# Weighted sums of gathered table rows: ScalarE scales two heads, VectorE adds all four in halves; look-up, inverse root and turns rewritten

## The chip, the cores and the metric

The kernel runs on one core of a Trainium2 chip. The metric is device time in microseconds of one execution, as the median of several. The core's engines run side by side and meet through semaphores: TensorE (PE in the profile, with its weight loads as PEld), VectorE (DVE), ScalarE (ACT), GpSimd (POOL) and SyncE (SP, which only issues transfers). Each engine executes its own stream strictly in the order in which it was written.

## What is computed

A small language-model tower over 32 x 128 tokens of width 64: an embedding built by a tree (with layer norms), self-attention of eight heads, a layer with a product-key memory, an RWKV-like layer, and a mixture of eight experts. The change touches the memory layer, and the layer norms everywhere. Cut to what matters:

```
scores, idx = top_k(sim, 16)                     # two lists of 16 keys out of 64, each head
index  = idx[0][:, None] + 64 * idx[1][None, :]
score  = scores[0][:, None] + scores[1][None, :]
final_scores, pk_idx = top_k(score, 16)
final_indices = take_along_axis(index, pk_idx)
w = softmax(final_scores)
k = einsum('bnhk,bnhkd->bnhd', w, keys_table[ind])    # 16 rows per token and head, weighted and summed
v = einsum('bnhk,bnhkd->bnhd', w, values_table[ind])
...
layer_norm(x) = (x - mean) * rsqrt(var + 1e-5) * gamma + beta
```

## The kernel before, in words

**Stages.** First the tree of embeddings (0 to about 240 us), then a software pipeline over 32 batches of 128 tokens (main loop, about 320 to 3500 us), then the experts, and at the end a gather of their rows, which VectorE multiplies by `keep`, cleans of not-a-number and adds, in `YGROUPS` groups.

**The memory layer.** Four of the eight heads (`DH`) go over the whole table: TensorE takes 32 tiles of the table per batch with weights that ScalarE makes (`dense`, L1361 and L1354). The other four (`GH`) are gathered: for every batch GpSimd issues 4 x 16 indirect transfers (`gather`, L646), each of which brings one table row of 128 floats for each of the 128 tokens into `got[:, head, rank, :]`, part of the buffer `mem`. The row numbers come from `row_now`, which VectorE writes at `COMMIT` (L1053) at the end of `candidates`. `mix` (L951 to L971) multiplies each gathered row by its weight in `w_now` and adds it to `kv_got` (in the buffer `early`): 16 instructions of 128 elements for each head, each waiting for the one before, 64 per batch. After head h is mixed (`got_mixed`), its slots may be filled for the next batch.

**Order.** All engines but SP and POOL build their stream with `weave`: every stage is a generator that yields the turn (0 to 31, the tiles of `dense`) at which it wants to go on, and in one turn the stages go round, one step each. So the constants at the top (`HN`, `LISTS`, `CANDS`, `COMMIT`, `MIXES` ...) place the work of a batch in the in-order streams. In iteration b, the streams hold the tiles and `mix` of batch b, `candidates` and `describe` of batch b+1, `pre` (first attention, `sim`, top-16 lists) of b+2, `tail` (second attention, RWKV) of b-1 and `gate` of b-2.

**GpSimd's order** per batch is: wait for `row_now`; for each head wait for `got_mixed` of the batch before, then 16 gathers. Nothing else is on that queue but one scatter (L629) before head 3.

```
for h in range(GH):
    if h == 0:
        pool.wait_ge(rows_ready, b + 1)
    pool.wait_ge(got_mixed, b * GH + (h + 1 - GH))
    for k in range(TOPK):
        pool.indirect_dma_start(out=got[:, h, k, :], ..., in_=t["kv_table"],
                                in_offset=...row_now[:, q, c:c + 1]...).then_inc(gathered[h], 16)
```

**Other places.** `look_up` (L873) turns places in the candidate list into table rows: a comparison of 1024 elements (L870, L890), a product with a table (L881, L892), and a reduction over the innermost axis of 16 (L883, L894). `inverse_root` (L679) makes 1/sqrt by a bit trick and three Newton steps.

Of the kernel before, what the change touches and what calls it, by code (L numbers as in the profile page):

```python
# [47 lines left out]
YGROUPS = 8  # L48
# [7 lines left out]
SHIFT = 2.0 ** 26  # L56
# [3 lines left out]
HN, Q, S, PEAK, SCALE, PT, ATT, EMBED, XT, SIM = 0, 3, 4, 5, 6, 7, 8, 8, 10, 11  # L60
LISTS = (13, 14, 18, 18, 18, 19, 19, 19, 19, 19, 22, 23, 23, 26, 26, 28, 28, 28, 29, 30)
CANDS = (0, 1, 2, 2, 2, 3, 4, 5, 5, 5, 5, 7, 7, 7, 8, 8, 9, 11, 11, 12, 15, 16, 17)
WEIGHTS, COMMIT = 17, 20
TRAITS, W_EXP = 9, 11
SPREADS, HOTS, SUMS, MARGIN = (19, 20, 22), (21, 22, 24), (24, 26), 26
S1, PEAK1, SCALE1, P1T, ATT1, Q1, LN1, HK, KVR = 12, 12, 13, 15, 15, 18, 17, 18, 19
WKV, EXW, MIX_T, RO, LN2, H2, KK, SG, MERGE, XM, GATE = 21, 21, 23, 25, 25, 26, 27, 28, 29, 30, 31
LOGITS, GATE_EXP, PICK, CUM, SLOT, KV_OUT, VAL = 0, 0, 2, 2, 3, 4, 6
MIXES = (0, 5, 8, 23)
# [55 lines left out]
def tower(nc, t, out):  # L125
    ctx = ExitStack()
    with ctx:
# [279 lines left out]
        got_mixed, kv_gotT_psum, kv_ready = sem("got_mixed"), sem("kv_gotT_psum"), sem("kv_ready")  # L407
# [257 lines left out]
        def _(dve):  # L665
# [13 lines left out]
            def inverse_root(st, scratch, n):  # L679


                _, _, var, bits, root, square = scratch
# [3 lines left out]
                c = 1.0  # L686
                for _ in range(3):
# [5 lines left out]
                    yield from st.step(V.scalar_tensor_tensor(y, a, 3.0 * c * c, y, ALU.subtract, ALU.mult))  # L693
                    c = -2.0 * c * c * c
# [177 lines left out]
            def look_up(st, clock):  # L872
# [3 lines left out]
                by_rank = prod.rearrange("p (h k i) -> p h k i", h=GH, i=TOPK)  # L876
                listed = past.rearrange("p i (h k) -> p h k i", h=GH)
# [3 lines left out]
                yield from st.step(V.tensor_tensor(by_rank, listed, wsel[:, :, :].unsqueeze(2).to_broadcast([P, GH, TOPK, TOPK]), ALU.mult))  # L881
                yield next(clock)
                yield from st.step(V.tensor_reduce(rowf[:, :, :], by_rank, AX.X, ALU.add))  # L883
# [66 lines left out]
            def mix(b, q):  # L950

                st = Steps(dve, dve_mix)
                for g in range(GH):
                    for k in range(TOPK):
                        yield MIXES[g] + k // 2
                        if k == 0:
                            if g == 0:
                                dve.wait_ge(w_now_ready, b + 1)
                            dve.wait_ge(gathered[g], b * 256 + 256)
                            if g == 0 and not (isinstance(b, int) and b < 2):  # L960
                                dve.wait_ge(kv_gotT_psum, b - 1)
                            i = V.tensor_scalar(kv_got[:, q, g, :], got[:, g, 0, :], w_now[:, g, 0:1], None, ALU.mult)
                        else:
                            st.settle()
                            i = V.scalar_tensor_tensor(kv_got[:, q, g, :], got[:, g, k, :], w_now[:, g, k:k + 1], kv_got[:, q, g, :], ALU.mult, ALU.add)  # L965
                        if k < TOPK - 1:
                            st.inc(i)
                            yield
                        else:
                            i.then_inc(got_mixed, 1)  # L970
                st.restart()  # L971
# [935 lines left out]
```

## Time and profile before

| | us |
|---|---|
| median of 3 executions | 3674.01 (3672.84 to 3678.53) |
| the profiled execution | 3675.39 |
| its span (first to last instruction) | 3673.7 |
| busy in the span: PE / DVE / ACT / POOL | 3156 / 3016 / 1910 / 2300 |
| start of batch 0's, 2's and 31's `mix` weights copy (L1062) | 334.5 / 532.2 / 3390.4 |
| last instruction of the main loop's gathers begins | 3444.20 |

The page gives busy time by engine, the span in slices, the chain of work that ended last, and groups of instructions. For an in-order engine what matters is which wait ends last in the stage at hand, so the rows below are taken mostly from the steady part, 1000 to 3000 us, and from one batch, 2114 to 2214 us. The last gather above is the last row of GpSimd's instructions up to 3445 us.

### The profile page before, as it was taken

The page shows a single profiled execution, that of the slowest core. Times are in us where ns is not written, and L with a number is a line of the kernel's source. Part 1 is how long each engine was busy: PE and PEld are TensorE (multiplying, and loading weights), DVE is VectorE, ACT ScalarE, POOL GpSimd, SP SyncE. Part 2 cuts the span into 40 slices and gives each one's busy share as a digit, 9 for nine tenths or more (in the row PEclk, how much of TensorE's full clock was granted, in tenths as well). Part 3 has the DMA queues.
Part 4 walks back from the last instruction along what each step waited for, and adds up shares of the span by engine and source line. Part 5 has one row for each costly group of instructions (what it writes and reads, how often), then busy time and mean ns, then how long its engine had stood idle before and what let it go on. Part 6 is the DMA issues. An engine that isn't in the chain of part 4 may idle for free.

```text
span 3673.7 us, 74030 instructions
## 1 busy us (share of the span) xinstructions
PE 3156.2 (86%) x21070; PEld 2275.9 (62%) x21419; DVE 3015.5 (82%) x15074; ACT 1909.5 (52%) x4232; POOL 2300.3 (63%) x2411
## 2 busy tenths in 40 slices
PE   5635999999999999999999999999999999999864
PEld 4523666666666666666666666666666666666643
DVE  5757889889888888898889988988888888987423
ACT  1002655655665655565556556655555565665510
POOL 1033776767676776777676777767776777777303
PEclk9998999999999999999999999999999999999855
DMA  4111444444444444444444444444444444444312
GB/s 122 43 29 46 146 128 127 127 129 130 128 129 126 136 127 130 129 130 130 125 127 127 133 126 130 131 125 132 129 131 129 129 128 126 131 131 137 106 24 39
DMA packets 250089, 430.36 MB, mean 117 GB/s; under 512 B 81977, under 2 KB 83172, under 8 KB 248992
## 3 DMA queue, kind: packets, MB, share of 16 engines
q1 hardware_dynamic: 181152, 289.10, 26.0%
q0 software_dynamic: 68608, 137.08, 14.0%
q8 instruction: 181, 2.97, 0.3%
q14 instruction: 148, 1.21, 0.1%
HBM read 421.15 MB, written 5.24 MB: 116 GB/s over the span
## 4 chain that ended last, share of the span: by engine, by line
DVE 56%; PE 27%; issue 7%; POOL 5%; ACT 4%; DMA 1%; DVEq 0%; SPq 0%; POOLq 0%; ACTq 0%
DVE early L965 10%; PE psD L1699 8%; PE psF L1691 5%; POOL mem L646 4%; ACT prob L1290 2%; DVE topi L926 2%; DVE topi L910 2%; DVE mem L945 2%; DVE prob L852 2%; PE psB L1498 2%; DVE mem L940 2%; DVE top L920 2%; PE psF L1693 2%; DVE sim L914 2%; DVE top L904 1%
## 5 line engine op out<-in xcount | busy, mean ns | idle before, releaser
L646 POOL DMA_INDIRECT mem<-in_kv_table,row_now x2048 | 2146.3, 1048 | 676.3 <-issue 598.8
L1699 PE MATMUL psD<-mem,weight 128*128 128x128 f32 x8192 | 1157.0, 286 | 18.5 <-ACT weight L1361 16.8
L1699 PEld LDWEIGHTS psD<-mem,weight 128*128 128x128 f32 x8192 | 1056.2, 197 | 163.7 <-issue 51.2
L1361 ACT ACTIVATE weight<-psF 128x512 f32<-128x512 f32 x1024 | 620.3, 606 | 877.9 <-PE psF L1693 874.5
L1691 PE MATMUL psF<-mem,pick 128*128 128x512 bf16 x2729 | 779.9, 387 | 20.7 <-ACT weight L1361 4.4
L965 DVE SCALAR_TENSOR_TENSOR early<-mem,w_now,early 128x128 f32<-128x128 f32 x1920 | 667.6, 348 | 46.4
L1693 PE MATMUL psF<-mem,forbid_b 128*128 128x512 bf16 x1021 | 392.6, 384 | 1.7
L1691 PEld LDWEIGHTS psF<-mem,pick 128*128 128x128 bf16 x3072 | 304.7, 100 | 140.5 <-issue 9.3
L1354 ACT ACTIVATE mem<-psA,lowest 128x512 bf16<-128x512 f32 x512 | 354.9, 693 | 2.9 <-PE psH L1682 2.2
L1354 ACT ACTIVATE mem<-psH,lowest 128x512 bf16<-128x512 f32 x512 | 351.4, 686 | 0.0
L614 POOL TENSOR_TENSOR tick_pool<-ones 128x1 f32<-128x1 f32 x188 | 45.0, 239 | 329.4 <-DVE row_now L1053 229.2
L1682 PE MATMUL psH<-mem,pick 128*128 128x512 bf16 x512 | 197.8, 386 | 0.0
L1682 PE MATMUL psA<-mem,pick 128*128 128x512 bf16 x511 | 194.5, 381 | 0.9 <-ACT mem L1259 0.7
L1693 PEld LDWEIGHTS psF<-mem,forbid_b 128*128 128x128 bf16 x1024 | 101.8, 99 | 126.0 <-issue 8.4
L623 POOL DMA_INDIRECT hid<-root_table,x_ids x32 | 31.2, 976 | 230.0 <-DMA root_table<-mem 220.6
L1259 ACT ACTIVATE mem<-psB 128x512 bf16<-128x512 f32 x224 | 126.4, 597 | 85.9 <-PE psB L1654 48.4
L1586 PE MATMUL psB<-ident,hn 128*128 128x128 f32 x32 | 12.5, 390 | 105.6 <-DVE hn L714 105.6
L926 DVE FIND_INDEX8 topi<-top,sim 128x8 uint32<-128x64 f32 x512 | 101.7, 219 | 0.0
L910 DVE FIND_INDEX8 topi<-top,prob 128x8 uint32<-128x64 f32 x512 | 101.4, 217 | 0.0
L845 DVE TENSOR_REDUCE mx_pre<-psB 128x8 f32<-128x1024 f32 x32 | 39.2, 1225 | 75.5 <-PE psB L1596 75.5
L914 DVE MATCH_REPLACE8 sim<-top,prob 128x64 f32<-128x64 f32 x512 | 100.7, 209 | 0.0
L1771 PE MATMUL psE<-vo,prob1T 128*128 128x64 f32 x512 | 67.7, 288 | 35.6 <-ACT prob1T L1259 35.6
(389 smaller groups left out, 5378.1 us busy)
## 6 DMA issues: line engine op xcount, KB each, us to landing
mem<-in_kv_dense SPq DMA_DIRECT2D x1024, 256.0 KB
mem<-in_kv_table,row_now POOLq DMA_INDIRECT x2048
mem<-in_L_tok_leaf_ids SPq DMA_DIRECT2D x4, 2048.0 KB, 10.5
mem<-in_L_tok_op_ids SPq DMA_DIRECT2D x4, 896.0 KB, 9.6
slots_x<-hid SPq DMA_DIRECT2D x4, 320.0 KB, 4.2
ex_in<-slots_x SPq DMA_DIRECT2D x8, 160.0 KB, 2.8
slots_y<-mem SPq DMA_DIRECT2D x8, 160.0 KB, 2.2
mem<-in_L_ffn_w SPq DMA_DIRECT2D x16, 64.0 KB, 2.1
```

Source lines behind the costliest of these rows:

```text
L646: pool.indirect_dma_start(out=got[:, h, k, :], out_offset=None, in_=t["kv_table"], in_offset=bass.IndirectOffsetOnAxis(ap=row_now[:, q, c: ...
L910: st.inc(V.max_index(places[u][:, 0:8], best[:, u, 0:8], values[:, u, :]))
L914: st.inc(V.match_replace(rest[:, s, :], best[:, u, 0:8], values[:, u, :], NEG))
L926: st.inc(V.max_index(places[u][:, 8:16], best[:, u, 8:16], rest[:, s, :]))
L965: i = V.scalar_tensor_tensor(kv_got[:, q, g, :], got[:, g, k, :], w_now[:, g, k:k + 1], kv_got[:, q, g, :], ALU.mult, ALU.add)
L1259: A.activation(dst, src, ACT.Copy, scale=scale).then_inc(done, 1)
L1354: A.activation(penalty[:, a % RING, :], margin_banks[a % 2], ACT.Relu, scale=-1.0, bias=lowest[:, :]).then_inc(marked, 1)
L1361: A.activation(weight[:, a % RING, :], score_banks[a % 2], ACT.Exp).then_inc(weighed, 1)
L1682: T.matmul(margin_banks[a % 2], pairs_of(a), margin[:, q, :], start=True, stop=True).then_inc(mark_psum, 1)
L1691: T.matmul(score_banks[a % 2], pairs_of(a), score_parts[:, q * PARTS + part, :], start=(part == 0), stop=False)
L1693: T.matmul(score_banks[a % 2], forbid_b[:, :], penalty[:, a % RING, :], start=False, stop=True).then_inc(tile_psum, 1)
L1699: mm = T.matmul(psD[:, head(h)], weight[:, a % RING, head(h)], table[:, a % SLOTS_T, h, :], start=(a == 0 and h == 0), stop=(a == TILES - ...
```

## The change

1. `mix`: heads 0 and 2 are multiplied by their weights on ScalarE (new `scale_rows`, 16 instructions of 128 elements each, in place in `got`, four per turn from turns 0 and 8). Heads 1 and 3 are multiplied on VectorE in one instruction of 2048 elements. Then VectorE adds all four heads in halves: 1024, 512, 256 and 128 elements.
2. `look_up`: the product is laid out with the rank outermost, and the reduction becomes four additions (512, 256, 128, 64 elements).
3. `inverse_root`: two rounds instead of three, the second with one more instruction; one instruction fewer for one column, two fewer for more. In the tree it is run 12 times with several columns.
4. The turns are placed anew. Among them: `MIXES` from (0, 5, 8, 23) to (9, 12, 17, 30), `COMMIT` from 20 to 16, `HN` from 0 to 2, `CUM` on TensorE from 2 to 1, `P1T` from 15 to 14.
5. `YGROUPS` from 8 to 4.

```diff
-YGROUPS = 8
+YGROUPS = 4
...
-SHIFT = 2.0 ** 26
+SHIFT = (256.0 / 3.0) ** 2
...
-WEIGHTS, COMMIT = 17, 20
+WEIGHTS, COMMIT = 15, 16
...
-MIXES = (0, 5, 8, 23)
+MIXES = (9, 12, 17, 30)
+SCALED, SCALES = (0, 2), (0, 8)
...
-                for _ in range(3):
+                for last in (False, True):
...
+                    if last:
+                        yield from st.step(V.scalar_tensor_tensor(a, a, 40.0 / 3.0, a, ALU.subtract, ALU.mult))
+                        yield from st.step(V.scalar_tensor_tensor(y, a, 80.0, y, ALU.add, ALU.mult))
...
+                def picked(values, to):
+                    per_rank = values.rearrange("p h i -> p i h").unsqueeze(3).to_broadcast([P, TOPK, GH, TOPK])
+                    yield from st.step(V.tensor_tensor(by_rank, listed, per_rank, ALU.mult))
+                    yield next(clock)
+                    n = TOPK // 2
+                    while n > 1:
+                        yield from st.step(V.tensor_tensor(by_rank[:, 0:n], by_rank[:, 0:n], by_rank[:, n:2 * n], ALU.add))
+                        n //= 2
+                    yield from st.step(V.tensor_tensor(to, by_rank[:, 0], by_rank[:, 1], ALU.add))
...
-                            i = V.scalar_tensor_tensor(kv_got[:, q, g, :], got[:, g, k, :], w_now[:, g, k:k + 1], kv_got[:, q, g, :], ALU.mult, ALU.add)
...
+                    rows = got[:, g, :, :]
+                    if g in SCALED:
+                        dve.wait_ge(got_scaled, b * len(SCALED) + (SCALED.index(g) + 1))
+                    else:
+                        dve.wait_ge(w_now_ready, b + 1)
+                        dve.wait_ge(gathered[g], b * 256 + 256)
+                        yield from st.step(V.tensor_tensor(rows, rows, cast_cols(w_now[:, g, :], P), ALU.mult))
+                    n = TOPK // 2
+                    while n > 1:
+                        yield from st.step(V.tensor_tensor(rows[:, 0:n], rows[:, 0:n], rows[:, n:2 * n], ALU.add))
+                        n //= 2
...
+            def scale_rows(b):
+
+                for g, turn in zip(SCALED, SCALES):
+                    for k in range(TOPK):
+                        yield turn + k // 4
+                        if k == 0:
+                            act.wait_ge(w_now_ready, b + 1)
+                            act.wait_ge(gathered[g], b * 256 + 256)
+                        i = A.activation(got[:, g, k, :], got[:, g, k, :], ACT.Copy, scale=w_now[:, g, k:k + 1])
+                        yield
+                    i.then_inc(got_scaled, 1)
```

What this makes of the streams is seen at three places of the loop's body. First VectorE at turns 11 and 12 (the look-up's first product, the second attention's maximum L845 or L849). Before:

```order
L881 TENSOR_TENSOR hot<-hot,wsel 128x1024
L965 SCALAR_TENSOR_TENSOR early<-mem,w_now,early 128x128 [waits dve_mix,dve_cand]
L883 TENSOR_REDUCE rowf<-hot 128x64
L845 TENSOR_REDUCE mx_tail<-psB 128x8 [waits s1_psum]
L884 CAST low<-rowf 128x64 [waits dve_cand]
L846 TENSOR_SCALAR mx_tail<-mx_tail 128x8 [waits dve_tail]
```

Now:

```order
L885 TENSOR_TENSOR hot<-hot,wsel 128x1024 [waits dve_cand]
L970 REGISTER_ALU [waits dve_cand]
L971 ISA [waits w_now_ready]
L972 TENSOR_TENSOR mem<-mem,w_now 128x2048 [waits gathered1]
L889 TENSOR_TENSOR hot<-hot 128x512
L849 TENSOR_REDUCE mx_tail<-psB 128x8 [waits s1_psum]
L975 TENSOR_TENSOR mem<-mem 128x1024 [waits dve_mix]
L889 TENSOR_TENSOR hot<-hot 128x256 [waits dve_cand]
```

Single instructions of 2048 and 1024 elements stand where 128-element ones stood, and the product with 2048 elements is ahead of the maximum. Second, `COMMIT` on VectorE (the copy to `row_now`, for which GpSimd waits). Before:

```order
L699 TENSOR_TENSOR hk<-hk,vecs 128x64 [waits dve_tail]
L910 MAX_INDEX topi<-top,prob 128x8 [waits dve_pre]
L910 MAX_INDEX topi<-top,prob 128x8 x7
L914 MATCH_REPLACE sim<-top,prob 128x64 x8
L920 MAX top<-sim 128x8 [waits dve_pre]
L920 MAX top<-sim 128x8 x7
L926 MAX_INDEX topi<-top,sim 128x8 [waits dve_pre]
L926 MAX_INDEX topi<-top,sim 128x8 x7
L1052 ISA
L1053 CAST row_now<-rowf 128x64 [waits got_mixed]
```

Now:

```order
L1056 TENSOR_REDUCE wz<-w_next 128x8 [waits w_exp,dve_cand]
L1057 RECIPROCAL wz<-wz 128x8 [waits dve_cand]
L1058 TENSOR_TENSOR w_next<-w_next,wz 128x128 [waits dve_cand]
L1061 ISA [waits dve_cand]
L1062 CAST row_now<-rowf 128x64 [waits got_mixed]
L100 ISA [waits dve_cand]
L915 MAX top<-prob 128x8 x4
L968 REGISTER_ALU
L975 TENSOR_TENSOR mem<-mem 128x1024 [waits got_scaled]
L1085 ISA [waits att1_psum]
```

The copy to `row_now` now stands ahead of the second attention's norm (L1085 on) and of the top-16 instructions that stood before it. Third, ScalarE at turns 0 and 1 (`weight` is the exponential of a tile, `mem<-psA` its mask). Before:

```order
L1361 ACTIVATE weight<-psF 128x512 [waits tile_mixed]
L1429 ACTIVATE lg<-lg 128x8 [waits lg_shifted]
L1297 REGISTER_ALU
L1259 ACTIVATE hnT<-psB 128x128 [waits hnT_psum]
L1351 REGISTER_ALU
L1353 REGISTER_ALU [waits mark_psum]
L1354 ACTIVATE mem<-psA,lowest 128x512 [waits tile_psum]
```

Now:

```order
L1382 ACTIVATE weight<-psF 128x512 [waits tile_mixed]
L1309 REGISTER_ALU
L1310 ISA [waits w_now_ready]
L1311 ACTIVATE mem<-mem,w_now 128x128 [waits gathered0]
L1450 ACTIVATE lg<-lg 128x8 [waits lg_shifted]
L1372 REGISTER_ALU
L1374 REGISTER_ALU [waits mark_psum]
L1375 ACTIVATE mem<-psA,lowest 128x512 [waits tile_psum]
L1311 ACTIVATE mem<-mem,w_now 128x128 x3
```

Four scaling instructions stand in each of turns 0 to 3 and 8 to 11, and the first of a head waits for a gather with the tiles queued behind it.

## Rows read from the trace of the kernel before

**Rows 1.** Windows: length, busy us (count) by engine, PEclk, DMA share, GB/s

```profile
1000.00:2000.00 1000.00, 924.38 (x6146) 661.77 (x6256) 891.14 (x4540) 592.23 (x1321) 707.73 (x717) 0.97 0.44 129
2114.60:2118.50 3.90, 1.62 (x9) 0.74 (x8) 3.43 (x22) 2.79 (x8) 2.98 (x4) 1.00 0.44 129
2118.50:2123.30 4.80, 4.80 (x22) 3.56 (x23) 4.66 (x40) 0.86 (x3) 3.58 (x5) 0.64 0.45 115
```

**Rows 2.** Source lines L1062, L1053: durations min/median/max ns, first and last start

```profile
L1062 DVE COPY w_now<-w_next x20: 179/188/366, 1027.4 to 2904.5; 128x64 f32<-128x64 f32 x20
L1053 DVE CAST row_now<-rowf x32: 174/176/189, 319.3 to 3351.7; 128x64 int32<-128x64 f32 x32
```

**Rows 3.** Waits, 1000 to 3000 us: total us, times, longest us

```profile
POOL tick_pool L614 <- DVE row_now L1053: 127.0, 20, 8.5
PE psE L1786 <- DVE hk L699: 41.4, 21, 2.0
PE psB L1586 <- DVE hn L714: 38.8, 20, 2.3
DVE mx_pre L845 <- PE psB L1596: 42.1, 20, 2.1
```

**Rows 4.** Groups by line and shape, DVE, 1000 to 3000 us: busy us, mean ns | idle before

```profile
L965 DVE SCALAR_TENSOR_TENSOR early<-mem,w_now,early 128x128 f32<-128x128 f32 x1213 | 421.4, 347 | 28.8
L881 DVE TENSOR_TENSOR hot<-hot,wsel 128x1024 f32<-128x1024 bf16 x20 | 39.0, 1950 | 0.0
L852 DVE TENSOR_TENSOR prob<-prob,zs_tail 128x1024 f32<-128x1024 f32 x20 | 24.1, 1207 | 0.0
L883 DVE TENSOR_REDUCE rowf<-hot 128x64 f32<-128x1024 f32 x20 | 24.2, 1212 | 0.0
L689 DVE SCALAR_TENSOR_TENSOR tail_a<-tail_y,tail_v 128x1 f32<-128x1 f32 x123 | 27.0, 220 | 4.4
L1049 DVE TENSOR_TENSOR w_next<-w_next,wz 128x128 f32<-128x128 f32 x20 | 5.8, 292 | 0.0
```

**Rows 5.** ScalarE in order of time: start us, us, instruction

```profile
2115.73 1.15 ACT L1381 ACTIVATE kv_tok<-psD,wz_now 128x128 f32<-128x128 f32 x4
2116.72 0.63 ACT L1361 ACTIVATE weight<-psF 128x512 f32<-128x512 f32 x1
```

**Rows 6.** GpSimd in order of time: start us, us, instruction [idle before]

```profile
497.28 0.23 POOL L614 TENSOR_TENSOR tick_pool<-ones 128x1 f32<-128x1 f32 x1 [1.03 <-DVE row_now L1053]
...
2147.86 0.24 POOL L614 TENSOR_TENSOR tick_pool<-ones 128x1 f32<-128x1 f32 x1
...
2153.72 1.92 POOL L646 DMA_INDIRECT mem<-in_kv_table,row_now  x1 [0.30 <-issue]
...
2159.69 0.94 POOL L646 DMA_INDIRECT mem<-in_kv_table,row_now  x1 [0.30 <-issue]
...
2163.43 1.75 POOL L646 DMA_INDIRECT mem<-in_kv_table,row_now  x1 [0.30 <-issue]
...
2181.00 0.22 POOL L614 TENSOR_TENSOR tick_pool<-ones 128x1 f32<-128x1 f32 x1 [7.28 <-DVE row_now L1053]
...
2185.45 3.28 POOL L646 DMA_INDIRECT mem<-in_kv_table,row_now  x1 [0.30 <-issue]
```

**Rows 7.** VectorE in order of time, the same stretch

```profile
2152.90 1.95 DVE L881 TENSOR_TENSOR hot<-hot,wsel 128x1024 f32<-128x1024 bf16 x1
...
2158.62 3.89 DVE L965 SCALAR_TENSOR_TENSOR early<-mem,w_now,early 128x128 f32<-128x128 f32 x10
...
2163.16 1.21 DVE L852 TENSOR_TENSOR prob<-prob,zs_tail 128x1024 f32<-128x1024 f32 x1
...
2185.63 2.27 DVE L940 TENSOR_TENSOR mem<-mem 128x4096 bf16<-128x4096 bf16 x1
```

**Rows 8.** Groups, POOL, 1000 to 3000 us: busy us, mean ns | idle before

```profile
L646 POOL DMA_INDIRECT mem<-in_kv_table,row_now x1298 | 1366.6, 1053 | 427.3 <-issue 377.0 <-POOL tick_pool L614 50.3
```

**Rows 9.** VectorE, the last group of the experts' rows

```profile
3667.18 0.43 DVE L1241 TENSOR_TENSOR mem<-mem,keep 128x256 f32<-128x256 f32 x1 [1.68 <-DMA mem<-slots_y,slot_g]
```

More of the change, by code:

```diff
@@ L55 @@
 MAGIC = float(0x5F3759DF)
-SHIFT = 2.0 ** 26
-HN, Q, S, PEAK, SCALE, PT, ATT, EMBED, XT, SIM = 0, 3, 4, 5, 6, 7, 8, 8, 10, 11
-LISTS = (13, 14, 18, 18, 18, 19, 19, 19, 19, 19, 22, 23, 23, 26, 26, 28, 28, 28, 29, 30)
-CANDS = (0, 1, 2, 2, 2, 3, 4, 5, 5, 5, 5, 7, 7, 7, 8, 8, 9, 11, 11, 12, 15, 16, 17)
-WEIGHTS, COMMIT = 17, 20
-TRAITS, W_EXP = 9, 11
-SPREADS, HOTS, SUMS, MARGIN = (19, 20, 22), (21, 22, 24), (24, 26), 26
-S1, PEAK1, SCALE1, P1T, ATT1, Q1, LN1, HK, KVR = 12, 12, 13, 15, 15, 18, 17, 18, 19
+SHIFT = (256.0 / 3.0) ** 2
+HN, Q, S, PEAK, SCALE, PT, ATT, EMBED, XT, SIM = 2, 3, 4, 5, 7, 7, 8, 8, 10, 11
+LISTS = (15, 16, 18, 18, 18, 18, 18, 18, 20, 20, 23, 23, 23, 26, 26, 26, 28, 28, 29, 30)
+CANDS = (2, 2, 3, 3, 3, 4, 4, 5, 5, 5, 6, 6, 6, 7, 8, 8, 9, 11, 11, 12, 13, 14, 15)
+WEIGHTS, COMMIT = 15, 16
+TRAITS, W_EXP = 13, 14
+SPREADS, HOTS, SUMS, MARGIN = (19, 21, 22), (21, 22, 24), (24, 26), 27
+S1, PEAK1, SCALE1, P1T, ATT1, Q1, LN1, HK, KVR = 12, 12, 13, 14, 15, 18, 17, 18, 19
 WKV, EXW, MIX_T, RO, LN2, H2, KK, SG, MERGE, XM, GATE = 21, 21, 23, 25, 25, 26, 27, 28, 29, 30, 31
-LOGITS, GATE_EXP, PICK, CUM, SLOT, KV_OUT, VAL = 0, 0, 2, 2, 3, 4, 6
-MIXES = (0, 5, 8, 23)
+LOGITS, GATE_EXP, PICK, CUM, SLOT, KV_OUT, VAL = 0, 0, 1, 1, 3, 4, 5
+MIXES = (9, 12, 17, 30)
+SCALED, SCALES = (0, 2), (0, 8)
 GOT_OUT = 3
@@ L880, in look_up @@
                 yield next(clock)
-                yield from st.step(V.tensor_tensor(by_rank, listed, wsel[:, :, :].unsqueeze(2).to_broadcast([P, GH, TOPK, TOPK]), ALU.mult))
-                yield next(clock)
-                yield from st.step(V.tensor_reduce(rowf[:, :, :], by_rank, AX.X, ALU.add))
+                yield from picked(wsel[:, :, :], rowf[:, :, :])
                 yield from st.step(V.tensor_copy(low[:, :, :], rowf[:, :, :]))
@@ L891, in look_up @@
                 yield next(clock)
-                yield from st.step(V.tensor_tensor(by_rank, listed, topf[:, 1, :, :].unsqueeze(2).to_broadcast([P, GH, TOPK, TOPK]), ALU.mult))
-                yield next(clock)
-                yield from st.step(V.tensor_reduce(low_f, by_rank, AX.X, ALU.add))
+                yield from picked(topf[:, 1, :, :], low_f)
                 yield from st.step(V.tensor_tensor(rowf[:, :, :], rowf[:, :, :], low_f, ALU.add))
@@ L953, in mix @@
                 for g in range(GH):
[L954 to L964, printed above, removed]
-                            i = V.scalar_tensor_tensor(kv_got[:, q, g, :], got[:, g, k, :], w_now[:, g, k:k + 1], kv_got[:, q, g, :], ALU.mult, ALU.add)
[L966 to L970, printed above, removed]
+                    yield MIXES[g]
+                    rows = got[:, g, :, :]
+                    if g in SCALED:
+                        dve.wait_ge(got_scaled, b * len(SCALED) + (SCALED.index(g) + 1))
+                    else:
+                        dve.wait_ge(w_now_ready, b + 1)
[5 more added lines that the diff above has]
+                        n //= 2
+                    if g == 0 and not (isinstance(b, int) and b < 2):
+                        dve.wait_ge(kv_gotT_psum, b - 1)
+                    V.tensor_tensor(kv_got[:, q, g, :], rows[:, 0], rows[:, 1], ALU.add).then_inc(got_mixed, 1)
                 st.restart()
@@ L1442, in batch @@
                 stages = [finish(b - 1, 1 - q)] if not isinstance(b, int) or b > 0 else []
-                stages += [dense(b, last)]
+                stages += [dense(b, last), scale_rows(b)]
                 if not isinstance(b, int) or b > 0:
```

10 lines of the change are left out of this document (4 added, 6 removed).

## The prediction

> **What bounds the kernel now.** I read the windows first [rows 1]. In the steady part no engine is full: of 1000 us, PE is busy 924, VectorE 891, GpSimd 708, ScalarE 592. One batch takes (2904.5 - 1027.4) / 19 = 98.8 us [rows 2]. The waits [rows 3] show two engines that wait for each other in turn: PE for VectorE at `hk` (2.0 us per batch) and `hn` (1.9 us), VectorE for PE at `mx_pre` (2.1 us). The idle time at `hn` costs PE more than itself: in the 4.8 us after it the granted clock is 0.64, and in the neighbouring stretch it is 1.00 [rows 1], so at the level of 1.2 GHz for most of that stretch. 36% of 4.8 is 1.7 us of PE's work.
>
> GpSimd looks idle, but its row in the table of busy time hides what its queue is worth. Between two of its gathers stand 0.30 us of issue [rows 6], which aren't counted as busy. It waits for work only once per batch, for `row_now`, 127.0 us in 20 batches [rows 3], 6.35 us each. So the gathers of a batch take 98.8 - 6.35 = 92.4 us of queue time. **That is the nearest wall behind VectorE**: a change that takes 9 us from VectorE can give at most 6.4 before GpSimd sets the pace, if the gathers stay as long as they are. They don't.
>
> **What makes a gather long.** Undisturbed it takes 0.94 us, so one starts every 1.25 us. [rows 6, 7] put beside each other: the gather at 2153.72 starts while VectorE's product L881 runs to 2154.85, and it ends at 2155.64, 0.79 us after it. The gather at 2163.43 ends 0.81 us after the L852 that ended at 2164.37. The gather at 2185.45, with L940 from 2185.63 to 2187.90, ends 0.83 us after it. So a gather whose first part falls into a long VectorE instruction with two tensor operands begins anew, in effect, 0.14 us before that instruction ends. Ten L965 of 0.35 us in a row delay nothing: the gather at 2159.69 takes 0.94. In the mean a gather takes 1053 ns [rows 8], so a batch loses 64 x 0.109 = 7.0 us.
>
> For an instruction of length L at a random moment the mean loss is L - 0.14 - 0.62 where L is over 1.25, and (L - 0.14)^2 / 2.5 below. For now that gives: L881 and L892 at 1.95, 1.19 each; two L852 at 1.21, 0.46 each; three comparisons at 0.12; and 2.33 as seen for L940: 6.0 of the 7.0. The estimate holds well enough.
>
> The Trainium skill (SBUF — State Buffer, "SBUF: two separate sides") says that VectorE and GpSimd share a pair of ports as an exclusive lock, taken by VectorE for a whole instruction if it has two SBUF inputs, against a GpSimd instruction that reads SBUF. The three long instructions agree with it. It doesn't ask for a long one: by it the 64 short L965 would lose 64 x 0.35^2 / 2.5 = 3.1 us per batch too, which the change would give back. The ten in a row lose nothing, so I don't count them; this case is in the first rival.
>
> **The change part by part**, per batch.
> - VectorE, `mix`: 64 instructions of 0.347 us [rows 4], 22.2 us, go. The new ones aren't in the trace. From 292 ns for 128 elements and 1207 for 1024 [rows 4] one element costs 1.02 ns; 2048 take 2.25 us, 512 take 0.68, 256 take 0.42. Two products and four times (1.21 + 0.68 + 0.42 + 0.29) are 14.9. Gain 7.3.
> - Look-up: the product falls from 1.95 towards 1.21, as it now reads and writes in order (bounds: unchanged, and 1.21), the reduction of 1.21 becomes 0.68 + 0.42 + 0.29 + 0.22 = 1.61. Twice: 6.3 to 5.6, gain 0.7, at the other bound a loss of 0.8. I take the gain, as L852 is f32, in order and broadcast in the same manner.
> - Inverse root: four norms of one column lose one instruction each, one norm of two columns loses two: 6 x 0.22 = 1.3 [rows 4]. In all VectorE has 9.3 us less of 88.
> - ScalarE gets 32 instructions. `kv_tok` is the same form out of PSUM: four from 2115.73 to the next start at 2116.72, 0.25 us each [rows 5]; so 8.0 us (bounds 0.25 and the 0.38 that one lasts alone: 8 to 12). Its busy time goes from 58.5 to about 67 of 97. All of it lies in turns 0 to 11, with two softmaxes in between. ScalarE runs up to two turns ahead of PE, which covers four instructions (1 us) per turn; where it doesn't, PE waits at S (turn 4) or at P1T. I put 1 us there, and it is covered as long as GpSimd is the slowest.
> - PE does the same work. `HN` two turns later takes away the wait for `hn` and its slow clock, 1.9 + 1.7 us. What is late next is `CUM`, now at turn 1 and behind `hn` on VectorE: up to 2.5 us. The product of 2048 elements stands behind `xm`, not ahead of it; the one at turn 12 stands ahead of the maximum L849, on which ScalarE's softmax waits: 2.25 us, part of it where VectorE used to wait.
> - GpSimd: two products lose 1.49 each, four adds of 1024 lose 0.46 each, four of 512 lose 0.12 each: 5.3. The look-up gives back 2 x 1.19 and takes 2 x (0.46 + 0.12 + 0.03): -1.2. L940 stands now in its worst place (2.33 seen, 1.51 in the mean): -0.4 as half of it. A queue that is never idle is hit more often: 7% more of 7, +0.5. Net +4.2, so **96.6 us per batch**. Bounds, as each hit depends on where in 1.25 us it falls: from 93.5 to 100.
> - `COMMIT` at turn 16 frees `row_now` from the 32 top-16 instructions ahead of it, so the 6.35 us of waiting go, and GpSimd stands in the way itself.
>
> So the rest of the kernel fits below 96.6: VectorE 78.8 busy and perhaps 10 of waits and gaps, PE 98.8 - 1.9 - 1.7 - part of the 2.0 at `hk` = some 94. GpSimd decides.
>
> **Where it doesn't help.** Gathers 0 and 1 already run without a pause: the second batch's `row_now` came at 497.28 with GpSimd waiting 1.03 [rows 6]. ScalarE now needs head 2's rows at turn 8. Three heads take 65.7 us from `row_now` (2181.00 less one batch to 2147.86 [rows 6, 2]), with the new losses and the landing some 70; turn 8 of 32 is 24 us. So batch 2 can start at 498 + 70 - 24 = 544 and not at 532.2: +12. Then 29 batches to the start of batch 31, which before took 3390.4 - 532.2 = 2858.2: now 29 x 96.6 = 2801.4, -56.8. The last batch is lighter, -3. The tree's norms lose 24 instructions of up to 0.22 us, 0 to 5.3, of which I take 2.5, and it is already in the 498. The end: fewer, larger groups. The last one starts at 3667.18 [rows 9] and has eleven instructions, each with 256 more elements at up to 0.26 us, so 0 to 2.9; +2. POOL's gathers there are about as free as before.
>
> Sum: 3675.4 (profiled) + 12 - 56.8 - 3 + 2 = 3629.6. The median of the runs is 1.4 below the profiled execution: **3628 us**. One microsecond per batch is 29 us of the whole.
>
> **The rivals.**
> - *GpSimd isn't hit as much as I count.* If the long instructions fall into favourable places of the 1.25 us, or the short L965 did cost something that goes, the batch takes what PE and VectorE need, about 94: 29 x 94 = 2726, then 3675 + 12 - 132 - 1 = 3554. For it: L852 is seen at a cost, but a comparison or a product at the right moment costs nothing. Against it: in steady operation the places repeat, and L940 hits the worst one in row after row of the trace.
> - *GpSimd is hit worse, and the kernel is slower.* The mechanism is the same, the place is `mix`: the two products and the first adds follow the end of a gather or another fixed event, and so always start just ahead of the next gather. Then the products lose 2.1 each and the adds of 1024 up to 1.1: 2 x 2.1 + 4 x 0.9 = 7.8 in place of 4.8, and the batch takes 99.6: 29 x 99.6 = 2888, 3675 + 12 + 30 - 1 - 1.4 = 3715. It decides from a net loss of 6.4 us per batch on.
> - *ScalarE takes back what VectorE gives.* Its 12 turns up to 11 hold 8 to 12 us more, and a late qT or prob1T stops PE, which then runs at the lower clock. At 4 us per batch on top of PE's 94 the batch takes 98: 29 x 98 = 2842, 3668. Against it: ScalarE is busy 592 of 1000 and waits for PE before most tiles.
>
> **How the numbers follow.** GpSimd at 95.5 to 97.7: 42%, likeliest. The first rival 25%, the second 20%, the third (with all that ends near no change) 13%. A measurement of this kernel can tell about 0.2%, 7 us, from no change. Faster: 0.42 + 0.25 = 0.67. Same: 0.13. Slower: 0.20. The range reaches to 93.7 us per batch below (3545) and 99.1 above (3700); the forecast's own range is 3597 to 3661.
>
> **What would show it.** GpSimd's wait for `row_now` near zero in the steady part. The mean gather at 64 x (x - 944) = 11 us, so x about 1115 ns. L972 near 2.25 us, L975's largest near 1.21, the look-up's product near 1.21. L1311 0.25 us apart. ScalarE waiting at L1311 for the third head's gather. VectorE's busy share down to 80 of 97. The prediction is wrong if GpSimd still waits for `row_now`, if PE and VectorE's waits for each other grow past their 6 us, or if gathers are as short as they are now.

## The result, and the profile after

| | before | after |
|---|---|---|
| median of 4 executions, us | 3674.44 | 3609.34 (3606.6 to 3612.18) |
| ratio, 95% interval | | 0.982 (0.980 to 0.984) |
| span of the profiled execution | 3673.7 | 3604.8 |
| start of batch 0 / 2 / 31 | 334.5 / 532.2 / 3390.4 | 334.0 / 541.9 / 3311.5 |

The kernel is faster by 1.8%, and the time is 19 us below the forecast. The span is 68.9 us shorter: batch 2 starts 9.7 us later, the 29 batches from there to batch 31 take 88.6 us less, and the rest takes 10.0 us more (293.3 instead of 283.3).

The views that answer to [rows 1 and 2], of the kernel after: windows, then the copies to `w_now` (a batch's start) and to `row_now`. One batch takes (2933.8 - 1022.5) / 20 = 95.57 us instead of 98.8.

```profile
1000.00:2000.00 1000.00, 940.41 (x6472) 673.34 (x6472) 867.40 (x4255) 698.89 (x1710) 753.23 (x744) 0.99 0.49 134
```

```profile
L1071 DVE COPY w_now<-w_next x21: 186/189/191, 1022.5 to 2933.8; 128x64 f32<-128x64 f32 x21
L1062 DVE CAST row_now<-rowf x32: 176/195/452, 313.0 to 3266.9; 128x64 int32<-128x64 f32 x32
```

Waits of the kernel after, 1000 to 3000 us (total us, times, longest us), GpSimd's, TensorE's, VectorE's and ScalarE's; they answer to [rows 3].

```profile
POOL tick_pool L615 <- DVE row_now L1062: 20.5, 12, 2.9
...
PE psB L1786 <- DVE prob L856: 53.1, 21, 2.6
PE psE L1830 <- DVE oh L1166: 31.9, 21, 1.9
PE psE L1807 <- DVE hk L703: 16.2, 21, 0.8
PE psD L1720 <- ACT kv_tok L1402: 13.8, 21, 0.7
...
DVE att L995 <- PE psB L1632: 87.5, 21, 4.2
DVE mx_pre L849 <- PE psB L1617: 46.8, 21, 2.5
...
ACT mem L1311 <- DMA mem<-in_kv_table,row_now: 27.8, 21, 2.1
```

The wait for `row_now` has nearly gone, as forecast. At `hn` TensorE no longer waits, at `hk` it waits 0.8 us instead of 2.0; in their place stand the second softmax (`prob`, 2.5 us per batch) and the gate (`oh`, 1.5). Smaller waits of before went too (for `prob1T` 1.1 us, for `xm` 0.75), and one for `kv_tok` came (0.7).

Groups by shape, 1000 to 3000 us (busy us, mean ns | idle before), which answer to [rows 4, 5, 8]:

```profile
L972 DVE TENSOR_TENSOR mem<-mem,w_now 128x2048 f32<-128x2048 f32 x42 | 96.1, 2289 | 3.6 <-DVE hot L885 2.2
L975 DVE TENSOR_TENSOR mem<-mem 128x1024 f32<-128x1024 f32 x84 | 101.8, 1212 | 0.0
L885 DVE TENSOR_TENSOR hot<-hot,wsel 128x1024 f32<-128x1024 bf16 x21 | 25.7, 1225 | 0.7
...
L1311 ACT ACTIVATE mem<-mem,w_now 128x128 f32<-128x128 f32 x672 | 232.9, 403 | 54.8 <-DMA mem<-in_kv_table,row_now 27.8 <-DVE w_now L1071 27.0
...
L647 POOL DMA_INDIRECT mem<-in_kv_table,row_now x1340 | 1440.9, 1075 | 441.0 <-issue 389.3 <-POOL tick_pool L615 51.7
```

VectorE's durations are as estimated. ScalarE's scaling instruction takes 0.40 us alone, and in a row one starts every 0.29 us, where the prediction had 0.25. The mean gather is 1075 ns, not the 1115 of the forecast. All this reads as if GpSimd now set the pace. The experiments show that it doesn't.

**Where in the batch the time went.** ScalarE's exponential of a tile (L1361, after L1382) runs once per turn, 32 times per batch. The distances between its starts, averaged over batches 10 to 27 and summed by turns, show where a batch spends its time (worked out from the traces; a column is the time that these turns take, and the rows below `after` are those of the experiments):

| us in turns | 30 to 0 | 1 to 5 | 6 to 12 | 13 to 16 | 17 to 25 | 26 to 29 | batch |
|---|---|---|---|---|---|---|---|
| before | 7.1 | 16.9 | 19.9 | 16.4 | 24.1 | 14.4 | 98.8 |
| after | 6.1 | 16.5 | 19.9 | 16.9 | 24.2 | 12.0 | 95.6 |
| turns | 7.1 | 15.3 | 20.1 | 18.5 | 23.9 | 14.1 | 99.0 |
| old_mix | 6.8 | 15.0 | 20.0 | 19.1 | 23.9 | 14.3 | 99.0 |
| mix3_23 | 6.1 | 14.7 | 19.7 | 16.4 | 24.5 | 17.7 | 99.0 |
| gathers60 | 6.1 | 16.5 | 19.7 | 17.0 | 24.3 | 12.0 | 95.6 |
| split | 6.1 | 18.4 | 19.7 | 18.4 | 24.2 | 12.1 | 98.8 |
| late_scale | 6.1 | 16.6 | 19.7 | 18.9 | 23.9 | 12.1 | 97.3 |
| early | 6.1 | 16.5 | 21.0 | 15.5 | 24.5 | 12.0 | 95.6 |
| best | 6.1 | 17.5 | 20.2 | 15.5 | 24.5 | 12.0 | 95.8 |

2.4 of the 3.2 us come from turns 26 to 29, where TensorE waits for `hk`, and 1.0 from turns 30 to 0. The lower clock is part of it: of the 27 spells at 1.2 GHz between 1000 and 3000 us before the change, 15 begin in turn 26, at the wait for `hk`, and 10 in turn 0, at the wait for `hn`; after it there is none in either place.

The same by TensorE's account, from the sum of its rows of waits and from the trace's records of the granted clock: before, 98.8 us per batch hold 7.1 us of waits and 2.4 us lost to spells at the lower level (1.2 GHz), 26 spells in 20 batches; after, 95.6 hold 5.7 and 0.85 (10 spells). What is left, 89.3 and 89.0 us, is TensorE's work. It is worked out as a remainder, so that the three add up proves nothing by itself; but the remainder stays between 88.6 and 89.3 us in all the runs below but one (commit20, 87.6), and the period moves with waits and clock. So of the 3.2 us gained 1.4 are waits and 1.5 are clock. What such a spell looks like, before the change, in windows of TensorE (busy, granted clock, DMA share, GB/s): 1.99 us of waiting for `hk`, then three microseconds at half clock.

```profile
2198.60:2201.60 3.00, 1.01 (x11) 1.00 0.27 81
2201.60:2204.60 3.00, 3.00 (x10) 0.50 0.44 131
```

### The profile page after: what moved, and what is told of

It is laid out like the page before. It is cut to its first block and busy times, and to the rows that moved or that the text cites. A ratio compares the mean times of both kernels' runs of the same rounds, so it can differ in the third digit from the quotient of the medians.

```text
span 3604.8 us, 73779 instructions
## 1 busy us (share of the span) xinstructions
PE 3125.4 (87%) x21419; PEld 2248.9 (62%) x21419; DVE 2834.2 (79%) x13532; ACT 2171.8 (60%) x5256; POOL 2374.8 (66%) x2411
## 3 DMA queue, kind: packets, MB, share of 16 engines
q0 software_dynamic: 68608, 137.08, 16.4%
q8 instruction: 181, 2.97, 0.4%
## 5 line engine op out<-in xcount | busy, mean ns | idle before, releaser
L647 POOL DMA_INDIRECT mem<-in_kv_table,row_now x2048 | 2201.2, 1075 | 675.8 <-issue 598.6
L1720 PE MATMUL psD<-mem,weight 128*128 128x128 f32 x8192 | 1131.7, 283 | 23.7 <-ACT kv_tok L1402 20.5
L1720 PEld LDWEIGHTS psD<-mem,weight 128*128 128x128 f32 x8192 | 1033.5, 194 | 168.2 <-issue 59.8
L1382 ACT ACTIVATE weight<-psF 128x512 f32<-128x512 f32 x1024 | 618.5, 604 | 585.0 <-PE psF L1714 582.0
L1712 PE MATMUL psF<-mem,pick 128*128 128x512 bf16 x3072 | 835.4, 381 | 0.0
L1311 ACT ACTIVATE mem<-mem,w_now 128x128 f32<-128x128 f32 x1024 | 354.9, 403 | 126.9 <-DMA mem<-in_kv_table,row_now 88.9
L975 DVE TENSOR_TENSOR mem<-mem 128x1024 f32<-128x1024 f32 (+2 forms) x384 | 297.3, 774 | 7.4 <-ACT mem L1311 5.2
L615 POOL TENSOR_TENSOR tick_pool<-ones 128x1 f32<-128x1 f32 x188 | 66.4, 353 | 183.2 <-DVE slot_s L1189 96.5
L972 DVE TENSOR_TENSOR mem<-mem,w_now 128x2048 f32<-128x2048 f32 x64 | 146.5, 2288 | 5.0 <-DVE hot L885 3.1
L1786 PE MATMUL psB<-ident,prob 128*128 128x128 f32 x256 | 48.1, 349 | 79.2 <-DVE prob L856 79.2
L849 DVE TENSOR_REDUCE mx_pre<-psB 128x8 f32<-128x1024 f32 x32 | 39.2, 1225 | 84.8 <-PE psB L1617 84.8
```

Source lines behind the costliest of these rows:

```text
L647: pool.indirect_dma_start(out=got[:, h, k, :], out_offset=None, in_=t["kv_table"], in_offset=bass.IndirectOffsetOnAxis(ap=row_now[:, q, c: ...
L972: yield from st.step(V.tensor_tensor(rows, rows, cast_cols(w_now[:, g, :], P), ALU.mult))
L975: yield from st.step(V.tensor_tensor(rows[:, 0:n], rows[:, 0:n], rows[:, n:2 * n], ALU.add))
L1311: i = A.activation(got[:, g, k, :], got[:, g, k, :], ACT.Copy, scale=w_now[:, g, k:k + 1])
L1382: A.activation(weight[:, a % RING, :], score_banks[a % 2], ACT.Exp).then_inc(weighed, 1)
L1712: T.matmul(score_banks[a % 2], pairs_of(a), score_parts[:, q * PARTS + part, :], start=(part == 0), stop=False)
```

## The experiments

Each edit is made to the kernel after, except where it says otherwise. Ratios are to the kernel before, measured again beside each run.

**gathers60: a shorter queue for GpSimd.**

```diff
-                    for k in range(TOPK):
+                    for k in range(TOPK if isinstance(b, int) and b == 0 else TOPK - 1):
```

(and the counts of landed gathers that VectorE and ScalarE wait for, to match)

> The changed kernel with 15 instead of 16 rows gathered per head from the second batch on (the sixteenth slot keeps an old row, so the memory layer's sums are not the reference's). That takes 4 gathers of 1.075 + 0.30 us from GpSimd's queue, 5.5 us per batch. If GpSimd's queue sets the period of 95.5 us (theory), the period falls by up to 5.5, to about 91 to 92, where PE's 90 us of work and its waits stop it, the wait for row_now comes back, and the kernel takes about 3490 to 3510 us. If PE and VectorE's waits for each other set it (rival) it stays at 95 and over, 3600 us.

3593.15 us, 0.978 (0.975 to 0.981). The kernel leaves out one row in sixteen per head. Its start of the batches, and its wait for `row_now`:

```profile
L1071 DVE COPY w_now<-w_next x21: 181/188/387, 1012.5 to 2923.5; 128x64 f32<-128x64 f32 x21
```

```profile
POOL tick_pool L615 <- DVE row_now L1062: 118.0, 21, 6.8
```

The period is (2923.5 - 1012.5) / 20 = 95.55 us, the same to 0.02. GpSimd simply waits 5.6 us per batch, as much as was taken from its queue. What the run gains lies outside the steady part: 10.0 us by the start of batch 7 (1012.5 for 1022.5), and most of the rest in the last batches. **GpSimd's queue did not set the period.** The theory fell.

**late_scale: head 2 scaled later.**

```diff
-SCALED, SCALES = (0, 2), (0, 8)
+SCALED, SCALES = (0, 2), (0, 11)
```

> The changed kernel with head 2 scaled by ScalarE from turn 11 instead of turn 8. Theory: the period is a loop, row_now, then the gathers of heads 0 to 2 (70 us), then ScalarE that waits for head 2 with the tiles behind it at turn 8, then 8 turns of 3 us to the next COMMIT, 95 us in all. Then the later turn takes 1.3 us of ScalarE's waiting away, the 1 us of waiting for row_now goes, the period is GpSimd's own 94.6, and batch 2 starts at about 533 instead of 542: 3570 us. Rival, GpSimd's queue alone: only the start gains, 3600 us. Second rival: the scaling lies in the turns of the second softmax (12, 13) and delays it; the period grows by 1 to 3 us.

3639.19 us, 0.990 (0.987 to 0.993), period 97.3. The second rival held: the 1.7 us more lie in turns 13 to 16 (18.9 instead of 16.9), where TensorE has a wait that the kernel after doesn't have, for the second softmax's transposed product, which ScalarE copies (0.7 us per batch), and the loss by the lower clock grows from 0.85 to 1.7 us.

```profile
PE psE L1792 <- ACT prob1T L1268: 14.3, 10, 1.4
```

**split: the product in four pieces, a step of the round each.**

```diff
-                        yield from st.step(V.tensor_tensor(rows, rows, cast_cols(w_now[:, g, :], P), ALU.mult))
+                        for k in range(0, TOPK, 4):
+                            st.inc(V.tensor_tensor(rows[:, k:k + 4], rows[:, k:k + 4], cast_cols(w_now[:, g, k:k + 4], P), ALU.mult))
+                            yield
+                        st.settle()
```

> The changed kernel with each product of 2048 elements as four of 512 (0.68 us each: VectorE has 2 x 0.45 us more). If long VectorE instructions lengthen the gathers by the rule of the prediction, the two products cost GpSimd 8 x 0.12 = 1.0 instead of 2.8 us per batch, the mean gather falls from 1075 to about 1047 ns and the period by up to 1.8 us, to 93.8: 3555 us. If the length of an instruction does not matter (every instruction with two tensor operands delays a gather that begins under it), the mean gather stays within 10 ns of 1075 and the time stays or grows by up to 0.9 us per batch.

3678.92 us, 1.001 (0.9995 to 1.0025).

```profile
L647 POOL DMA_INDIRECT mem<-in_kv_table,row_now x1297 | 1332.5, 1027 | 426.8 <-issue 376.7 <-POOL tick_pool L615 50.1
```

```profile
PE psB L1789 <- DVE prob L856: 63.0, 20, 3.2
PE psE L1833 <- DVE oh L1169: 38.0, 20, 2.3
```

The mean gather fell to 1027 ns, further than the 1047 expected, and still the whole gain of the change was gone: the period is 98.8. The pieces and the additions behind them spread through the work of the second softmax and of the gate, and TensorE waits there for 3.15 instead of 2.5 us and 1.9 instead of 1.5, with 3.2 us of clock lost per batch instead of 0.85. So GpSimd was relieved and TensorE hindered, and TensorE decided.

**ygroups8: eight groups at the end.** The groups' semaphores had been halved with their number; four of `gathered` are used again.

```diff
-YGROUPS = 4
+YGROUPS = 8
...
-                                        ...then_inc(y_gathered[b // YB], 16)
+                                        ...then_inc((y_gathered + gathered)[b // YB], 16)
```

> The changed kernel with the last stage in eight groups again. The stretch from the start of batch 31 to the end is 293.3 us, before the change 283.3. By the trace 5.6 of these 10 us lie ahead of the experts and 4.4 in the last stage (last gather +1.2, the work behind it +2.6, the last transfer +0.6). Theory: the stretch falls to 289, the kernel by 4.4 us to 3605. Rival: the gathers there are later for another reason and it falls by less than 1.

3599.93 us, 0.979 (0.977 to 0.982), the shortest but one of the kernels that compute everything. From the last group's last gather to the end it takes 8.3 us, as before the change, and 11.6 with four groups; the 32 gathers take 42.9 us from the first, with four groups 44.0, before 42.7. That is 4.3 us, as expected, though the gathers began 1.4 us later after batch 31's start, so that the stretch is 290.4 us. The other 3.8 us of the span lie ahead of batch 31, where nothing was changed.

**early: heads 0 and 1 mixed away from the second softmax.**

```diff
-MIXES = (9, 12, 17, 30)
+MIXES = (5, 9, 17, 30)
```

> The changed kernel with heads 0 and 1 mixed from turns 5 and 9 instead of 9 and 12, so that no product of 2048 elements (2.29 us) and no addition of 1024 (1.22 us, between the maximum and its scaling) stands at the second softmax of turn 12. Theory, new after the first runs: the period is TensorE's work (about 89 us) and its idle time (5.7) and what the lower clock costs (0.85), and the largest idle time is the wait for the second softmax's product, 53.1 us in 21 batches. Then that wait falls from 2.5 to about 1 us, the lower clock behind it goes, and the period falls to 93.3, or to 94.6 if GpSimd's queue is the next wall: 3545 to 3585 us. Rival: VectorE is as full before turn 12, the delay moves to the first softmax or to the embedding's sum (turns 6 to 8), and the period stays within 0.5 of 95.6.

3604.59 us, 0.981 (0.978 to 0.984), period 95.6. The rival held. Turns 13 to 16 fall by 1.4 us, and turns 6 to 12 take 1.1 more: head 0's additions now stand at the first softmax, and VectorE waits 1.9 us per batch ahead of them for ScalarE's scaling. TensorE's waits in this run:

```profile
PE psB L1786 <- DVE prob L856: 34.3, 21, 1.6
PE psE L1830 <- DVE oh L1166: 32.9, 21, 2.0
PE psB L1626 <- DVE prob L856: 27.4, 21, 1.5
PE psE L1807 <- DVE hk L703: 16.6, 21, 0.8
```

There is no spell at the lower clock in 20 batches here, although TensorE waits 6.3 us per batch, more than after the change: the 0.85 us of clock won go into 0.6 us more of waits and 0.3 more in the remainder. And GpSimd's queue is full (wait for `row_now` 3.5 us in all, mean gather 1091 ns).

**early60: both edits.** The edits of early and gathers60 together.

> Two edits at once: heads 0 and 1 mixed from turns 5 and 9 (run early), and 15 instead of 16 rows gathered per head (run gathers60; the sums of the memory layer are not the reference's). Each alone left the period at 95.6 us. Theory: the changed kernel stands between two walls of the same height, TensorE with its waits on one side and GpSimd's queue on the other, so only both together help. Then the period falls to 92 to 94 us, 3500 to 3550 us, GpSimd waits again for row_now, and TensorE's clock stays whole. Rival: TensorE and VectorE alone hold 95.6 in both, and the period stays there, 3585 us.

3597.35 us, 0.979 (0.977 to 0.981). The period is 95.9, and GpSimd waits 4.5 us per batch again.

```profile
POOL tick_pool L615 <- DVE row_now L1062: 94.9, 21, 6.4
```

So the two walls of equal height do not exist either: the rival held, TensorE and VectorE alone need 95.6 to 95.9 in this order.

**early_pieces: as early, the four pieces back to back in the product's place.**

```diff
+                        for k in range(0, TOPK, 4):
+                            st.inc(V.tensor_tensor(rows[:, k:k + 4], rows[:, k:k + 4], cast_cols(w_now[:, g, k:k + 4], P), ALU.mult))
+                        yield
+                        st.settle()
```

> Run early with each product of 2048 elements as four of 512, one right behind the other in the same place of the order (in run split other work stood between the pieces, also at the second softmax). VectorE has 0.45 us more per product. If GpSimd's queue is the wall in run early (its mean gather 1091 ns, no wait for row_now), and pieces cost it less than one long product, the mean gather falls to 1060 to 1070 ns and the period by 1 to 2 us to about 94, 3560 us. If pieces back to back hold a gather as one long instruction does, the mean gather stays at 1090 and the period at 95.6 or a little over. If the wall is TensorE and VectorE, the mean gather falls and the period stays.

3613.95 us, 0.984 (0.982 to 0.986), period 96.1: the mean gather fell to 1029 ns, GpSimd waits 3.9 us per batch, and the period is 0.5 us longer than in run early, as TensorE waits 6.7 instead of 6.3 us and three spells at the lower clock came back (0.26 us). The last case of the expectation held.

```profile
L647 POOL DMA_INDIRECT mem<-in_kv_table,row_now x1333 | 1371.6, 1029 | 438.2 <-issue 387.3 <-POOL tick_pool L615 50.9
```

**commit20: COMMIT back at turn 20.**

```diff
-WEIGHTS, COMMIT = 15, 16
+WEIGHTS, COMMIT = 15, 20
```

> The changed kernel with COMMIT back at turn 20. If the earlier COMMIT matters only by the 32 top-16 instructions ahead of the copy, with GpSimd's queue as the wall (the prediction's step), row_now comes some 12 us later and the period grows by up to 6. Theory now: the loop is row_now, 66 us of gathers for heads 0 to 2 and their landing, ScalarE at turn 8 of the next batch with the tiles behind it, and from there to COMMIT. From turn 20 to turn 8 are 20 turns, 60 us: ScalarE waits some 8 us for head 2 in each batch, and the period grows to 102 to 106 us, 3800 to 3900 us, with the lower clock behind each wait. Rival: the gathers have slack enough and the period stays within 1 us.

3867.36 us, 1.053 (1.050 to 1.055), period 103.8. The expected loop is there, with its row of ScalarE's waits, 10 us in each batch, and TensorE behind it (turns 6 to 12 take 28.7 us):

```profile
ACT mem L1311 <- DMA mem<-in_kv_table,row_now: 203.8, 20, 12.5
```

**mix3_23: head 3 mixed where it was.**

```diff
-MIXES = (9, 12, 17, 30)
+MIXES = (9, 12, 17, 23)
```

> The changed kernel with head 3 mixed from turn 23, where it was before the change, instead of 30. Theory: of the 3.2 us per batch that the change gained, most lies at turns 26 to 28 and 31, where VectorE's mix stood between the norms for which TensorE waits. Then TensorE's wait for hk grows from 0.8 towards the 2.0 us of before with a spell at the lower clock behind it, and the period comes back by 1.5 to 3, to 97 to 98.5: 3650 to 3690 us. Rival: five instructions of 4.9 us in all do not disturb as sixteen did, and the period stays within 0.5 of 95.6.

3695.46 us, 1.0055 (1.004 to 1.007), period 99.0, so slightly slower than the kernel before, and above the range that was expected. Turns 26 to 29 grow by 5.7 us, turns 1 to 5 shrink by 1.8, since the product of head 3 then isn't ahead of the gate. Two of TensorE's three longest waits are now those for the end of the RWKV part (`ysr`) and its norm (`hk`), where VectorE has the mix in between:

```profile
PE psE L1804 <- DVE ysr L1127: 58.2, 21, 2.8
PE psB L1786 <- DVE prob L856: 50.9, 20, 2.6
PE psE L1807 <- DVE hk L703: 41.4, 21, 2.0
```

**old_mix: the mix of before, all else changed** (64 instructions of 128 elements, `MIXES` (0, 5, 8, 23), nothing on ScalarE).

> The changed kernel with the mix of before: 64 instructions on VectorE from turns 0, 5, 8 and 23, none on ScalarE. Look-up, inverse root, turns and four groups at the end stay changed. If the gain comes from the mix (7.3 us less on VectorE and its last head out of the way of the norms), the period goes back to 98 to 99.5 and the time to 3670 to 3710 us. If it comes from the turns and the other parts, it stays at 95.6 to 96.5, 3600 to 3630 us.

3671.93 us, 0.999 (0.997 to 1.000), period 99.0. Without the new mix and its turns nothing is gained. Which part of the new mix matters was not separated: no run multiplies all four heads on VectorE and keeps the additions in halves, so what ScalarE's share is worth stays open.

**turns: the kernel before with the changed turns alone.**

```diff
-WEIGHTS, COMMIT = 17, 20
+WEIGHTS, COMMIT = 15, 16
...
-S1, PEAK1, SCALE1, P1T, ATT1, Q1, LN1, HK, KVR = 12, 12, 13, 15, 15, 18, 17, 18, 19
+S1, PEAK1, SCALE1, P1T, ATT1, Q1, LN1, HK, KVR = 12, 12, 13, 14, 15, 18, 17, 18, 19
```

(and the other turns of the change, but `MIXES`)

> The kernel before with the changed turns alone; its mix (and the mix's turns), look-up, inverse root and eight groups stay. TensorE's wait for hn (1.9 us) and the lower clock behind it should go, the wait for row_now fall from 6.35 us towards 0 without a gain, since GpSimd is not the wall. If turns alone carry the gain: 3610 us or less. If VectorE, at 88 us of work per batch with the look-up and the lists packed into fewer turns, is late elsewhere: 3660 to 3720 us.

3671.28 us, 0.999 (0.997 to 1.000), period 99.0. The wait for `hn` has gone (turns 1 to 5: 1.6 us less) and turns 13 to 16 take it back (2.1 more, a wait of 2.6 us for the second softmax in place of 1.1). GpSimd's wait for `row_now` did not fall with the earlier COMMIT but rose to 8.4 us per batch, with no effect: it was slack, not a cost. Beside old_mix it also shows that look-up, inverse root and four groups together change nothing that can be measured, as long as the old mix is there.

**best: what the runs suggested together.** Eight groups, and

```diff
-MIXES = (9, 12, 17, 30)
+MIXES = (8, 9, 17, 30)
```

with head 1's product in four pieces.

> The changed kernel with eight groups at the end (run ygroups8, -8 us), heads 0 and 1 mixed from turns 8 and 9 (the first addition of head 0 then stands right behind the first softmax's product and ahead of the sum att, where VectorE waits 4.2 us in each batch; nothing of mix is left at either softmax), and head 1's product in four pieces, back to back. Theory: TensorE's waits decide. The second softmax's stretch loses the 1.4 us per batch that it lost in run early, and the 1.2 us that run early lost at the first softmax do not come back, since its head 0 stood ahead of it at turn 5; GpSimd's queue is shorter by some 1.4 us than the 95.4 it had in run early. The period falls to 94.2, the kernel to 3555 to 3570 us. Rival: 5 us more of VectorE's work between turns 8 and 11 make the look-up or the maximum of turn 12 late, and the period stays within 0.5 of 95.6: 3590 to 3610 us.

3597.53 us, 0.980 (0.978 to 0.982), no different from ygroups8: the rival held. Turns 13 to 16 gave their 1.3 us, and turns 1 to 5 took 1.0 back. There TensorE's waits are longer by only 0.3 us than after the change, but ten spells at the lower clock in 20 batches now lie there; after the change they lay at the second softmax. The period is 95.8, not 94.2.

## Why the prediction was right in its result and wrong in its reason

The time lies within the range and near the forecast. By the forecast's own terms, from 3629.6: batch 2 starts 2.1 us earlier than worked out (541.9 against 544), 29 batches with the lighter last one take 28.8 us less (2769.6 against 2798.4), the end takes 8 more (+10 in place of +2). 3629.6 - 2.1 - 28.8 + 8 = 3606.7, the profiled execution. That it came so near is partly because these errors cancel, and partly luck: the 96.6 us per batch were GpSimd's queue, the 95.6 measured are TensorE's work, waits and clock.

- **"GpSimd decides" is wrong.** This is the step that failed. The period of 95.6 us stays with 5.5 us taken from GpSimd's queue (gathers60), and 2% are lost with gathers as short as 1027 ns (split). A queue that waits 6.35 of 98.8 us is nearly full, but that it is the next wall was inferred from its fill alone. The forecast of 96.6 was built on it. The first rival (the batch takes what TensorE and VectorE need) is nearer to what happened, but its 94 us were 1.6 too few, for the reason in the next point.
- **"The rest of the kernel fits below 96.6, PE some 94"** was the term behind it. I took the waits that go and put no new ones in their place. They came: 2.5 us at the second softmax, 1.5 at the gate, in place of 1.9 at `hn` and 1.2 at `hk`. Both were named as what is late next (`CUM` up to 2.5, the product of 2048 ahead of the maximum 2.25), with about the right size, but weren't added to TensorE's sum, as they were thought to be covered by GpSimd. With them TensorE's account (89.0 of work, 5.7 of waits, 0.85 of clock) gives 95.6.
- **`HN` later gives 1.9 + 1.7 us**: too much. The 1.7 us for the lower clock were read from one spell and counted for every batch, but such a spell begins there in 10 of 20 batches, so 0.85 us in the mean. In run turns these turns gain 1.6 us, in the changed kernel 0.4, as head 3's product now stands ahead of the gate (mix3_23 has 14.7 us in these turns).
- **What gained instead** was hardly in the forecast: the mix of head 3 out of the way of the norms at turns 26 to 29, 2.4 us. Half of it is the wait for `hk` (2.0 to 0.8 us), the other half the clock: 15 spells of 1.7 us in 20 batches stood there, and the prediction put none there. The new mix gains it only at turn 30: at turn 23 these turns take 17.7 us, more than the 14.3 of the old mix there. Whether the old mix would gain it at a later turn was not tried; two of its instructions to a turn, it would run past turn 31.
- **VectorE 9.3 us less**: its busy time fell from 1784 to 1736 us in 2000, per batch from 88.2 to 82.9, so 5.3. The estimate added up durations of short instructions, which overlap their neighbours (before, an L965 of 0.35 us starts at 2152.63 and the next instruction at 2152.90); which term holds the difference was not tried. The single durations (2.25, 1.21, 0.68) were met within 0.04 us.
- **ScalarE 8.0 us more**: 698.89 less 592.23 per 1000 us is 66.8 against 58.5 per batch, 8.3. It was no bound, and the third rival did not come. Nor did the second: the kernel is faster.
- **GpSimd +4.2 us**: (1075 - 1053) x 64 gives +1.4. The two products cost it 2.8, as estimated (2.97), the additions of 1024 1.5 (1.84), and L940 (now L951) only 1.2 where 1.9 was reckoned. As GpSimd is not the wall, this didn't enter the time.
- **COMMIT frees `row_now`, so 6.35 us go**: the wait went, but it had cost nothing, and the earlier turn alone does not take it away (8.4 us in run turns). What COMMIT at turn 16 does is keep the loop from `row_now` over three heads' gathers to ScalarE's turn 8 out of the way; at turn 20 that loop costs 8.2 us per batch. The prediction used this loop for the start alone, where it was right: +9.7 us for a forecast of +12.
- **The end**: +2 was meant for larger groups. They cost 4.3 (3.3 behind the last gather, forecast 0 to 2.9, and 1.0 in the gathers). Another 5.6 us came ahead of the experts, which the forecast had as -3: the last batch's `mix` of head 3 at turn 30 ends at 87.3 us after the batch's start, 7.7 later than before, and the last second attention follows it. That this is its cause was read from the two traces, not tried.
- **The signs to look for**: the wait for `row_now` (1.0 us per batch), the three durations and ScalarE's wait for the third head (1.3 us per batch) came as told. The mean gather didn't, ScalarE's spacing was 0.29 us for 0.25, and VectorE was busy 83 us of 95.6 for 80 of 97. None of those that came could tell a full queue from one that sets the pace.

## What to carry to other kernels

An engine that hardly waits is not yet the wall; take some work out of its queue, leaving the order of the others alone, and see whether the period moves. When a wait is removed from an in-order engine, add to its sum the waits that stand next in line, even if another engine is thought to cover them. Where several engines meet at many places of one loop, moving work away from one meeting place can give to the next what it takes from the first, as in runs turns, early and best. And what the lower clock costs is to be counted over many batches, not from one spell.

## What was not expected of the hardware

**Pieces back to back do not hold a gather.** In run early the product of 2048 elements costs a gather that begins under it 1.51 us in the mean. In run early_pieces four of 512, at the same place and 2.5 us in all, cost 0.13 per product. VectorE's instructions of one such place, then GpSimd's over the same time:

```profile
2067.32 2.57 DVE L973 TENSOR_TENSOR mem<-mem,w_now 128x512 f32<-128x512 f32 x4
```

```profile
2066.66 0.94 POOL L647 DMA_INDIRECT mem<-in_kv_table,row_now  x1 [0.30 <-issue]
2067.91 0.94 POOL L647 DMA_INDIRECT mem<-in_kv_table,row_now  x1 [0.30 <-issue]
2069.16 0.95 POOL L647 DMA_INDIRECT mem<-in_kv_table,row_now  x1 [0.30 <-issue]
```

Two gathers begin under the four pieces and take 0.94 and 0.95 us, as if VectorE were idle; in run early, under the one long product that starts at 2097.93, it is

```profile
2098.69 2.34 POOL L647 DMA_INDIRECT mem<-in_kv_table,row_now  x1 [0.30 <-issue]
```

So the prediction's rule (a gather begins anew shortly before the end of the long instruction) holds for single ones. For pieces of 0.69 us in a row it would have given each gather some tenths of a microsecond. By the lock of the Trainium skill (SBUF — State Buffer, "SBUF: two separate sides") each of the four, with its two SBUF inputs, would hold the ports for its whole length; these rows do not show that. Why they don't was not tried.

**The lower clock doesn't follow the sum of the waits.** 6.3 us of waits per batch and no spell in 20 batches in run early, 5.7 us and ten spells after the change, 7.1 us and 26 spells before. Where the spells fall moved with the order of the work (behind the second softmax after the change, at the batch's start in run best). What decides it stays open.
